# A two-layer graph network: order of the last products, earlier x loads, and up to 36 products per edge group

**Trace summary.** How to read it: one execution, slowest core, us unless ns; L and a number is a source line. 1 busy time by engine, 2 the same in 40 slices (tenths; PEclk the granted TensorE clock), 3 DMA queues, 4 the chain that set the end, 5 groups by cost and what they waited for, 6 DMA issues and landing times.

```text
span 598.1 us, 14425 instructions
## 1 busy us (share of the span) xinstructions
PE 489.5 (82%) x4288; PEld 396.4 (66%) x4288; DVE 409.7 (69%) x1711; ACT 327.5 (55%) x814; POOL 406.0 (68%) x423
## 2 busy tenths in 40 slices
PE   1399999896897798999769789798989879879970
PEld 0167776684675585787658577586768768668870
DVE  5696867676686588679767658579776767664144
ACT  1376666555565457557655545556665655454125
POOL 6777777777777777777777777677777777770000
PEclk9999999567566868589966887789997999799995
DMA  7523323332323323333332332233332323220003
GB/s 253 142 75 87 86 79 85 80 89 78 89 69 83 86 73 84 87 83 94 80 82 71 82 84 71 71 86 86 83 88 76 85 77 81 76 80 6 2 13 96
DMA packets 74336, 49.05 MB, mean 82 GB/s; under 512 B 53463, under 2 KB 67213, under 8 KB 74125
## 3 DMA queue, kind: packets, MB, share of 16 engines
q0 software_dynamic: 13312, 27.29, 16.3%
q1 hardware_dynamic: 60941, 20.77, 14.0%
HBM read 36.18 MB, written 1.60 MB: 63 GB/s over the span
## 4 chain that ended last, share of the span: by engine, by line
PE 42%; POOL 19%; issue 14%; DVE 12%; DMA 4%; ACT 4%; SPq 4%; DVEq 1%; ACTq 0%
POOL work L775 19%; PE ps L809 11%; PE ps L831 11%; PE ps L846 8%; PE ps L635 3%; PE ps L821 3%; DVE work L908 3%; SPq L769 2%; PE ps L566 2%; ACT AT L964 2%; PE ps L586 2%; DVE work L898 1%; DMA xb<-in_x 1%; DVE work L940 1%; DMA bases<-in_first 1%
## 5 line engine op out<-in xcount | busy, mean ns | idle before, releaser
L775 POOL DMA_INDIRECT work<-in_x,idx x336 | 327.6, 975 | 107.5 <-issue 99.4
L964 ACT CAST AT<-ps 128x350 f32 x416 | 196.8, 473 | 94.8 <-PE ps L849 51.0
L846 PE MATMUL ps<-work 128*128 128x350 f16 x416 | 141.5, 384 | 16.2 <-ACT AT L964 9.6
L908 DVE TENSOR_SCALAR work<-work 128x350 f16<-128x350 f16 x416 | 113.6, 322 | 36.3 <-PE ps L846 30.6
L831 PE MATMUL ps<-work 128*128 128x39 f32 x672 | 114.5, 329 | 28.9 <-issue 28.9
L831 PEld LDWEIGHTS ps<-work 128*128 128x128 f32 x672 | 106.9, 242 | 38.2 <-issue 32.6
L809 PE MATMUL ps<-AT 128*128 128x128 bf16 (+1 forms) x1575 | 112.3, 231 | 0.0
L809 PEld LDWEIGHTS ps<-AT 128*128 128x128 f16 (+1 forms) x1575 | 102.5, 105 | 0.8
L846 PEld LDWEIGHTS ps<-work 128*128 128x128 f16 x416 | 57.0, 137 | 56.7 <-ACT AT L964 29.9
L775 POOL DMA_INDIRECT AT<-in_x,idx x80 | 77.4, 968 | 24.4 <-issue 23.8
L849 PE MATMUL ps<-work 128*128 128x25 f16 x416 | 87.5, 212 | 0.0
(11 more groups left out here) (118 smaller groups left out, 495.1 us busy)
## 6 DMA issues: line engine op xcount, KB each, us to landing
work<-work SPq DMA_DIRECT2D x312, 32.0 KB
work<-in_x,idx POOLq DMA_INDIRECT x336
work<-in_efT SPq DMA_DIRECT2D x52, 64.0 KB
hT<-in_xT SPq DMA_DIRECT2D x1, 1600.0 KB, 10.8
xb<-in_x SPq DMA_DIRECT2D x25, 64.0 KB, 2.2
out<-work SPq DMA_DIRECT2D x6, 256.0 KB
AT<-in_x,idx POOLq DMA_INDIRECT x80
AT<-in_rows SPq DMA_DIRECT2D x1, 512.0 KB, 3.9
```

The source lines that it names most:

```text
L775: pool.indirect_dma_start(gathered_tile(u, j), None, x, bass.IndirectOffsetOnAxis(idx[:, t:t + 1], 0))\
L846: nc.tensor.matmul(psA[j % 2], own[j], mv[:, j, :], start=True, stop=False, skip_group_check=True).then_inc(mv_used, 1)
L908: nc.vector.tensor_scalar(mv[:, j, :], iota[:, 0:CCOLS], m_key[:, t:t + 1], None, ALU.is_equal).then_inc(mv_done, 1)
L964: nc.scalar.copy(AT[:, :, bass.ds(base[j], CWIN)], psA[j % 2].rearrange("p (a w) -> p a w", w=CWIN)).then_inc(copied, 1)
```

**Old kernel.**

| what | before |
|---|---|
| device time, median of 3 runs | 595.52 us (595.24 to 598.22) |
| the profiled execution's own time | 600.03 us |
| its span from the first to the last instruction | 598.1 us |
| busy PE / DVE / ACT / POOL | 489.5 / 409.7 / 327.5 / 406.0 us |
| mean granted TensorE clock | 0.843 of full speed |
| GpSimd gathers (L775), two groups | 336 + 80, 975 and 968 ns each |
| TensorE products AT times y (L809), main group | 1575 records, 231 ns each |

**Reference program.**

```python
# 3125 nodes of 128 features, 53125 edges sorted by dst, edge features of 16
def _L0_gnn_ref(node_feat, edge_feat, src, dst, ...):
    e = (edge_feat @ We1 + be1) @ We2 + be2
    msg = relu(e + node_feat[src])
    pooled = segment_sum(msg, dst, num_segments=3125)
    h = (1.0 + eps) * node_feat + pooled
    h = relu(_bn(h @ Wm1 + bm1, ...)) @ Wm2 + bm2
    return _bn(h, ...)

def _L1_gnn_ref(x1, W1, b1, W2, b2, src, dst):
    aggr = segment_sum(x1[src], dst, num_segments=3125)
    return x1 @ W1.T + b1 + aggr @ W2.T + b2

x = _layernorm(x + _L0_gnn_ref(x, ...), axis=-1)
x = _layernorm(x + _L1_gnn_ref(x, ...), axis=-1)
```

**Modification.** Three things change. `FILL`, the limit of products per group, goes from 30 to 36, and the plan of pairs is made anew with it. `node_load` of a block is placed six groups ahead of the block's slot instead of one. In `late_pe` the left pairs are ordered anew: between the steps of the last node chain stand shares of 3, 6, 5, 8, 3 and 9 pairs of chunks 5, 6, 0 and 1, then the rest of these; behind them come chunks 0 and 1's pairs with block 23, and the left pairs of each further chunk stand directly in front of that chunk's last products.

```diff
 XB = 3
+AHEAD = 6
...
-FILL = 30
+FILL = 36
...
         def edges_sp(sp):
-            loads_at = {s - 1: q for q, s in enumerate(NODE_SLOT)}
+            loads_at = {max(s - AHEAD, 0): q for q, s in enumerate(NODE_SLOT)}
...
+        SHARES = (3, 6, 5, 8, 3, 9)
...
         def late_pe(pe):
-            soon = [(d, b) for c in (5, 6, 0, 1) for b in range(LAST) for d in zones(c) if (d, b) in LEFT and b < LAST - 1]
-            later = [(d, b) for c in (0, 1, 2, 3, 4, 5, 6) for d in zones(c) for b in range(LAST)
-                     if (d, b) in LEFT and (d, b) not in soon]
+            left = [(d, b) for c in (5, 6, 0, 1) for d in zones(c) for b in range(LAST - 1) if (d, b) in LEFT]
+            left += [(d, b) for c in (2, 3, 4) for d in zones(c) for b in range(LAST) if (d, b) in LEFT]
+            left += [(d, LAST - 1) for c in (0, 1, 5, 6) for d in zones(c) if (d, LAST - 1) in LEFT]
+            by_chunk = [[p for p in left if p[0] in zones(c)] for c in range(CHUNKS)]
+            between = [p for c in (5, 6, 0, 1) for p in by_chunk[c] if p[1] < LAST - 1]
             opened = set()
...
-            share = -(-len(soon) // (2 * len(LATE_SLOTS)))
+            def some(n):
+                pairs = between[:n]
+                del between[:n]
+                for d, b in pairs:
+                    by_chunk[d // ZONES].remove((d, b))
+                if pairs:
+                    add_pairs(pairs)
+
             for i, u in enumerate(LATE_SLOTS):
                 node_pe_counts(pe, u)
                 if i == 0:
                     pe.wait_ge(copied, TILES)
                     pe.wait_ge(lo_done, LAST - 1)
-                add_pairs(soon[2 * i * share:(2 * i + 1) * share])
+                some(SHARES[2 * i])
                 node_pe_end(pe, u)
-                add_pairs(soon[(2 * i + 1) * share:(2 * i + 2) * share])
+                some(SHARES[2 * i + 1])
+            some(len(between))
             pe.wait_ge(lo_done, LAST)
-            add_pairs(later)
+            for c in (0, 1):
+                add_pairs(by_chunk[c])
             pe.wait_ge(lo_done, BLOCKS)
             for c in range(CHUNKS):
+                if c > 1 and by_chunk[c]:
+                    add_pairs(by_chunk[c])
                 add_pairs([(d, LAST) for d in zones(c)]).then_inc(acc_done, 1)
```

**Outcome.** New time over old: 0.984, so faster.

The kernel takes 586.5 us (median of 4 runs, 586.26 to 587.62) against 595.8 us before (median of 4 runs here): ratio 0.984, interval 0.981 to 0.987, 9.3 us less. A ratio compares undisturbed runs of both kernels on the same chip, so it is not always the quotient of two medians. The profiled execution took 586.26 us with a span of 584.5 us. The profiled execution of before took 600.03 us, 4.2 us above its median: so the spans of the two traces lie 13.6 us apart, not 9.3, and a difference of the two is to be read with that in mind.

A forecast was written before the change was run, and what follows sets the result against it. The prediction took GpSimd's gathers to bound the edge stage, with the larger gain behind the edges. Its terms, 3 + 7.7 + 3.5, made about 14 us less: 581.5 us, between 575 and 589 us.

The forecast's parts named there:

- GpSimd's gathers pace the edges: Edge stage: the gathers on GpSimd bound the kernel; idle before them is 99.4 us issue gap, 6.5 us waits for sums.
- A stall on VectorE or TensorE costs time only where it reaches GpSimd's waits: Edge stage: only stalls reaching GpSimd's 6.5 us of waits cost time; most of VectorE's stall for x is slack.
- 3 us at the end of the edges, at most 6.5: End of the edges: earlier x loads let the sums release gather buffers sooner, gaining 3 us, at most 6.5.
- 7.7 us from the order: Behind the edges: some 44 pairs of chunks 2 to 6 move behind chunk 0's last products, saving 7.7 us.
- 3.5 us from fewer pairs left: Behind the edges: twelve pairs a group instead of ten leave about 20 fewer pairs for the end, saving 3.5 us.
- At most a dozen pairs for each later chunk: Final chain: each chunk brings at most a dozen pairs, about 2 us, as VectorE needs per chunk, so it stays fed.
- The way to the other side: Edge stage rival: six further products per group make GpSimd wait, 21 us more against 11 saved, about 605 us; slower: 0.06.

**Why the prediction was right in its direction, and where it failed.**

The forecast was 581.5 us (575 to 589), 14 us less. Measured were 586.5 us, 9.3 us less, and in a second measurement 582.6 us, 16.2 us less by the medians (ratio 0.9723, 0.9697 to 0.9748). The main cause of the gain lies behind GpSimd's last gather: the stretch from there to the end shrank from 59.4 to 46.1 us, in both traces of the changed kernel. Of these 13.3 us, 4.4 us lie between the last gather and VectorE's add on x for block 23 (the last node block but one) and come from the earlier x loads; 8.9 us lie between that add and the end and come from the new order, with about 2 us of them from fewer pairs left by the 36 products per group.

That the forecast's sum of 14.2 us came so near the 13.6 us between the spans of the two traces is partly luck. It put 3 us on the end of the edges and 11.2 us on the part behind; the traces have 4.7 and 8.9 us, so that two errors nearly cancel.

**GpSimd's gathers pace the edges: held.** With the change GpSimd waits about 1 us for sums in the whole span, all of it no longer than the issue gap that stands before every gather. VectorE's waits for gathered rows grow from 22.3 to 72.1 us, and the last gather ends where the gathers and their issue gaps, added up from the first gather on, put it.

**"A stall on VectorE or TensorE costs time only where it reaches GpSimd's waits": failed.** This is the step that broke. A stall also costs time where no later wait for gathered rows is left to take it up. In the trace before, VectorE waits for gathered rows for the last time at 504.4 us; behind that come two waits for x, 3.8 and 4.1 us long, the second until 533.7 us, when GpSimd had four gathers more to begin:

```profile
504.35 0.69 DVE L940 TENSOR_TENSOR work<-ps,work 128x512 f32<-128x512 f32 x1 [0.35 <-DMA work<-in_x,idx]
...
511.03 0.29 DVE L593 TENSOR_TENSOR xb<-xb,ps 128x128 f32<-128x128 f32 x1 [3.77 <-DMA xb<-in_x]
```

So VectorE and TensorE were still behind when the gathers were over. VectorE began its work on the last group's rows 7.1 us behind the last gather without having to wait for them, and block 23's add came 11.5 us behind it. With the early loads alone the two are 2.9 and 7.2 us. With only block 22's load early, which takes away the 4.1 us and leaves 33.0 us of waits for x standing, they are 2.6 and 6.7 us: VectorE waits for gathered rows four times more between 518 and 539 us, so that the stall of 3.7 us before that is taken up. The time falls by 3.2 us (ratio 0.9947, 0.9914 to 0.998), where all 25 early loads bring 4.5 us (0.9924, 0.9881 to 0.9967). In the traces one load thus gives the whole gain in this stretch; the times agree with that, but their intervals are too wide to say what share of the time it brings. This lag of block 23's add is not the length of the last stall: with the new order alone that stall is only 2.5 us, and the lag still 11.6 us. Nor is it TensorE's clock: between the last gather and block 23's add the mean granted clock was 0.97 before, 0.93 with the early loads alone (7.2 us) and 1.00 with the 36 products alone (14.5 us).

**3 us at the end of the edges, at most 6.5: mis-sized.** There are two terms, not one: the 4.4 us behind the last gather, and GpSimd's waits. Of the 6.5 us of those, 0.3 us at each of nine is the issue gap that every gather has; the excess over the gap, summed over all gathers, is 3.8 us in the trace before and nothing in the trace after. A wait row is therefore not a price: the gap that follows anyway has to be taken off. The second trace of the changed kernel has this gain in full: its gathers were busy about as long as before (404.6 and 405.0 us), and the last one ended 4.0 us sooner (534.7 instead of 538.7 us). In the first trace longer gathers hid it, and the last one ended only 0.3 us sooner.

**7.7 us from the order: nearly held.** The list behind the last node chain had 57 pairs, 49 of them of chunks 2 to 6, where the forecast counted about 52 and 44. The new order alone brings the first chunk 8.8 us sooner behind block 23's add (16.7 instead of 25.5 us), of which 1.6 us come back as waits of VectorE at chunks 3 and 4: about 7 us. TensorE ran at full clock in this stretch with either order.

**3.5 us from fewer pairs left: too much by nearly half.** The plan leaves 137 pairs instead of 149, 12 fewer and not 20. With the new order, 36 products shorten the way from block 23's add to the end by 1.9 us, most of it by taking away the waits at chunks 3 and 4. The two terms behind the edges come to 8.9 us instead of 11.2.

**At most a dozen pairs for each later chunk: not so, but VectorE's chain stays fed.** By the plan chunks 2, 3 and 4 (counted from 0) bring 16, 12 and 20 pairs. VectorE waits all the same only 0.29 us between its seven chunks, at chunk 4, and the chain lasts 22.8 us where it lasted 22.4. With the order alone chunks 3 and 4 bring 20 pairs each, and the waits are 1.6 us.

**The way to the other side was real.** The forecast's rival said that six more products per group hold TensorE back. By themselves they do: with 36 products alone the kernel is slower, ratio 1.0058 (1.0002 to 1.0115), with 9.0 us of waits on GpSimd and block 23's add 14.5 us behind the last gather. It is some 3.5 us and not 21. In the traces both signs are gone once VectorE no longer stalls for x: the whole change has 7.1 us and no wait of GpSimd above its issue gap. The three parts are not a sum: the order and 36 products without the early loads gave no measurable gain (0.9981, 0.9934 to 1.0028), with them the ratio is 0.984 and 0.972. No run has the early loads and the new order with 30 products, so what the 36 products add to these two in time is not shown.

**Why 9 us in one measurement and 16 in the other.** The changed kernel took 3.9 us less in the second measurement, and the kernel before 3.0 us more. Behind the last gather both traces of the changed kernel agree to 0.1 us; they differ in the end of the gathers, 538.4 and 534.7 us. GpSimd's 416 gathers, back to back in both, were busy for 408.6 us in the first and 404.6 us in the second: 4.0 us for 3.7 us of difference. What lengthened the gathers in the first is not shown. Nor is it shown where the median run of the kernel before, 4.2 us under the profiled one in the first measurement, has its shorter time.

**What to carry to other kernels.**

Where one engine paces a stage, the stalls of the others that no later wait for it takes up are not slack: look at how far behind the pacing engine they are when it finishes, and price the stage by that lag, not only by the waits it causes. Order the work behind such a stage by what opens the final chain: put ahead of it only what the first chunk needs, and check in a running sum that the later chunks bring no more than the consumer has time for. Put more filler on an engine only together with what gives it the room; try the parts both alone and together, since their effects here did not add.

**What the runs showed of the hardware.**

A gather's bar on GpSimd is not its arrival. In the chain of waits of the changed kernel (first row) the transfer on which VectorE waits is counted from 527.04 us, the start of its gather's bar, and the rows are there at 530.68 us. The bar itself, in GpSimd's timeline (second row), ends at 527.98 us, 2.7 us before that. Behind the very last gather, whose bar ends at 538.43 us, VectorE's add on the rows (third row) starts 2.65 us later, released by their arrival:

```profile
527.04 3.64 DMA work<-in_x,idx
...
527.04 0.94 POOL L776 DMA_INDIRECT work<-in_x,idx  x1 [0.30 <-issue]
...
541.08 0.69 DVE L941 TENSOR_TENSOR work<-ps,work 128x512 f32<-128x512 f32 x1 [0.19 <-DMA work<-in_x,idx]
```

Over the 48 groups for which VectorE waited in this trace, the add started 1.5 to 3.3 us behind the bar of the group's last gather. The Trainium skill, "Perfetto Trace Analysis", section "DMA Instruction — SWDGE (GPSIMD)", says that such a bar ends when the last descriptor is generated and not when the data has moved; the trace agrees. So of the 7.1 us from the last gather's bar to block 23's add, 2.6 us are the arrival of the last rows, which none of the three parts touches.

The changed kernel's runs lie closer together: they span 1.4 us (586.26 to 587.62, 4 runs) and 1.3 us (582.24 to 583.57, 5 runs) in the two measurements, while ten runs of the kernel with one early load span 6.4 us (592.93 to 599.34) and ten of the one with the new order alone 7.8 us (589.32 to 597.14). The cause is not shown. That GpSimd no longer waits for the other engines is not enough: with the early loads alone it does not either, and ten runs span 5.0 us (590.14 to 595.12).
